# Fewer idle matmuls, one multiplication on another engine, and a new order in a two-layer transformer

**Profiler page.** How to read it: one execution, slowest core, us unless ns; L and a number is a source line. 1 busy time by engine, 2 the same in 40 slices (tenths; PEclk the granted TensorE clock), 3 DMA queues, 4 the chain that set the end, 5 groups by cost and what they waited for, 6 DMA issues and landing times. The chain is left out here.

```text
span 369.1 us, 10847 instructions; the slowest of 8 cores (368.0 to 369.1 us)
## 1 busy us (share of the span) xinstructions
PE 348.4 (94%) x4056; PEld 303.3 (82%) x4056; DVE 282.6 (77%) x1067; ACT 250.0 (68%) x794; POOL 186.5 (51%) x230
## 2 busy tenths in 40 slices
PE   8899999999999999998999899999996898999993
PEld 6888987999799988887887787887885688899972
DVE  2498875866895588866376896698899987999883
ACT  3646747675768669783378999899889964244433
POOL 5002346032535433676554478775788733574724
PEclk9999999999999999999999999999999999999998
DMA  6965710300050153000002001020010000000002
GB/s 172 321 191 116 175 65 2 88 3 2 2 115 3 37 136 87 3 2 3 2 0 60 2 13 35 2 60 4 2 37 12 3 2 1 0 2 0 16 28 73
DMA packets 12628, 17.28 MB, mean 47 GB/s; under 512 B 1568, under 2 KB 9760, under 8 KB 12192
## 3 DMA queue, kind: packets, MB, share of 16 engines
q1 hardware_dynamic: 12576, 16.59, 17.3%
HBM read 10.03 MB, written 1.05 MB: 30 GB/s over the span
## 5 line engine op out<-in xcount | busy, mean ns | idle before, releaser
L391 POOL TENSOR_TENSOR a_probs<-a_probs,a_inv 128x512 f32<-128x512 f32 x32 | 35.4, 1116 | 84.2 <-DVE a_inv L669 84.2
L461 ACT ACTIVATE a_probs<-a_scores,a_negmax 128x128 f32<-128x128 f32 x128 | 49.8, 395 | 11.9 <-DVE a_negmax L202 11.9
L1806 ACT ACTIVATE c_probs<-c_scores,c_negmax 128x128 f32<-128x128 f32 x128 | 49.7, 394 | 0.4 <-DVE c_negmax L202 0.3
L1681 POOL TENSOR_TENSOR c_probs<-c_probs,c_inv 128x512 f32<-128x512 f32 x32 | 33.6, 1061 | 11.5 <-DVE c_inv L2003 11.5
L202 DVE CUSTOM_DVE_ANT_0 c_scores<-c_score,masks 128x128 f32<-128x128 f32 x128 | 28.9, 284 | 5.5 <-PE c_score L2465 3.5
L202 DVE CUSTOM_DVE_ANT_0 a_scores<-a_score,masks 128x128 f32<-128x128 f32 x128 | 28.9, 285 | 4.2 <-ACT a_probs L461 2.0
L487 ACT COPY a_probsT<-a_trans 128x512 f32<-128x512 f32 x32 | 18.4, 582 | 9.7 <-PE a_trans L975 7.9
L461 ACT ACTIVATION_READ_ACCUMULATOR a_probs<-a_scores,a_negmax 128x1 f32 x128 | 24.6, 192 | 0.0
L1806 ACT ACTIVATION_READ_ACCUMULATOR c_probs<-c_scores,c_negmax 128x1 f32 x128 | 24.6, 192 | 0.0
L2465 PE MATMUL c_score<-c_kT,c_q 64*64 64x128 f32 x512 | 17.7, 275 | 3.5 <-DVE c_negmax L202 3.5
L3093 PE MATMUL d_down<-d_w,d_hT 128*128 128x256 f32 x84 | 19.4, 381 | 0.9 <-DVE x L3359 0.9
(11 more groups left out here) (316 smaller groups left out, 1237.4 us busy)
## 6 DMA issues: line engine op xcount, KB each, us to landing
a_v_shifted<-a_v SPq DMA_DIRECT2D x6, 512.0 KB, 4.8
a_staged<-L_attn_w_qkv SPq DMA_DIRECT2D x5, 512.0 KB, 11.3
c_v_shifted<-c_v SPq DMA_DIRECT2D x12, 128.0 KB, 2.3
x<-L_attn_x SPq DMA_DIRECT2D x4, 256.0 KB, 9.5
a_staged_o<-L_attn_w_out SPq DMA_DIRECT2D x2, 512.0 KB, 14.0
out<-x SPq DMA_DIRECT2D x8, 128.0 KB, 1.7
d_rows<-L_ffn_w_down SPq DMA_DIRECT2D x1, 704.0 KB, 10.5
d_rows<-L_ffn_w_gate SPq DMA_DIRECT2D x1, 640.0 KB, 6.0
```

The source lines that it names most:

```text
L391: nc.gpsimd.tensor_tensor(e[:], e[:], inv[:, j % 2, k, :].unsqueeze(2).to_broadcast([P, QUAD, 2 * W]), ALU.mult).then_inc(normed, 1)
L461: last = nc.scalar.activation(E[j % 2][k][:, u, :], Sm[k][:, u, :], ACT.Exp, bias=negmax[:, k, u:u + 1], scale=-1.0, accum_out=sums[:, j % ...
L1681: nc.gpsimd.tensor_tensor(e[:], e[:], inv[:, j, k, :].unsqueeze(2).to_broadcast([P, QUAD, 2 * W]), ALU.mult).then_inc(normed, 1)
L1806: last = nc.scalar.activation(E[j][k][:, u, :], Sm[k][:, u, :], ACT.Exp, bias=negmax[:, k, u:u + 1], scale=-1.0, accum_out=sums[:, j, k, u ...
```

**Starting point.**

| what | value |
|---|---|
| time, median of 3 runs | 370.67 us (370.43 to 371.09) |
| time of the profiled execution | 370.82 us |
| span of its slowest core | 369.1 us |
| TensorE matmul busy | 348.4 us, 94% |
| TensorE weight load busy | 303.3 us, 82% |
| VectorE busy | 282.6 us, 77% |
| ScalarE busy | 250.0 us, 68% |
| GpSimd busy | 186.5 us, 51% |

**Reference program.**

```python
x = layernorm(x + windowed_attention(x))          # 16 heads of 64, window 64         (phase a)
x = layernorm(x + sqrt((x @ cos(theta + tn))**2
                     + (x @ sin(phi + pn))**2))   # "phases"                          (phase b)
x = layernorm(x + gated_local_and_latent_attention(x))  # 16 heads of 16, 64 latents  (phase c)
x = layernorm(x + fp4_ffn(x))                     # hidden size 704                   (phase d)

def fp4_linear(x, w):      # both operands are quantised in blocks of 16
    scale = max(|x| over the block) / 6
    q = nearest_of_fp4_grid(x / scale) * scale
    return q @ quantised(w).T
h = silu(fp4_linear(x, w_gate)) * fp4_linear(x, w_up)
y = fp4_linear(h, w_down)
```

**Patch.**

- h_quantised of tile 6 (the last but one of phase d) moves from GpSimd's stream to VectorE's, which had the function already.
- Of TensorE's calls that issue idle matmuls, idle(At(0)), idle(At(1)) and idle(At(2)) (16, 8 and 20), eight keep_busy of 8, one of 14 and one of 6 go. Left are 16 and 14 about the first transposes, 14 and idle(LAST) (8, moved to the end) at the end of phase a, and 8 at the start of c.
- The calls of all engines stand in another order in phases a, c and d. No call is added.

The diff, cut to the calls that go, the moved multiplication and an example of the reordering of each phase:

```diff
--- before.py
+++ after.py
                 pe.wait_ge(ident_set, 1)
                 fill(At(0), "x", 0)
-                idle(At(0))
                 fill(At(0), "q", 0)
...
                 turn(At(1), 0, 1)
-                project(At(0), 3, 1)
-                scores(At(1), 2)
                 fill(At(2), "q", 0)
                 fill(At(2), "q", 1)
-                idle(At(1))
-                mix(At(1), 0, 0)
-                mix(At(1), 0, 1)
                 fill(At(2), "q", 2)
                 turn(At(1), 1, 0)
+                fill(At(2), "q", 3)
                 scores(At(1), 3)
+                project(At(0), 3, 1)
+                fill(At(2), "k", 0)
+                mix(At(1), 0, 0)
...
-                scores(At(2), 3)
-                idle(At(2))
-                turn(At(2), 1, 0)
...
                 mix(LAST, 1, 0)
                 mix(LAST, 1, 1)
-                keep_busy(nc, spare, ident, 8)
+                turn(LAST, 2, 0)
+                turn(LAST, 2, 1)
...
                 turn(LAST, 3, 0)
                 turn(LAST, 3, 1)
-                idle(LAST)
                 mix(LAST, 2, 1)
                 mix(LAST, 3, 0)
-                keep_busy(nc, spare, ident, 8)
                 keep_busy(nc, spare, ident, 14)
                 mix(LAST, 3, 1)
                 project(LAST, 3, 0)
                 project(LAST, 3, 1)
-                keep_busy(nc, spare, ident, 14)
+                idle(LAST)
...
                 fill(At(0), "x", 0)
-                keep_busy(nc, spare, ident, 6)
-                keep_busy(nc, spare, ident, 8)
                 keep_busy(nc, spare, ident, 8)
                 fill(At(0), "q", 0)
                 fill(At(0), "l", 0)
                 fill(At(0), "k", 0)
-                keep_busy(nc, spare, ident, 8)
+                late_transposes(At(2))
+                late_transposes(At(3))
                 fill(At(0), "s", 0)
-                late_transposes(At(2))
-                keep_busy(nc, spare, ident, 8)
-                keep_busy(nc, spare, ident, 8)
-                keep_busy(nc, spare, ident, 8)
-                keep_busy(nc, spare, ident, 8)
                 scores(At(0), 0, first=True)
-                late_transposes(At(3))
...
                 h_over(At(6))
                 h_quantised(At(5))
-                h_quantised(At(6))
+                root(At(1))
                 root(At(2))
...
                 h_up_half(0)
+                h_plus(At(6))
                 h_largest_half(0)
-                residual(At(3))
+                h_minus(At(6))
+                h_quantised(At(6))
+                variance(At(1))
                 statistics(At(2))
```

More of the change, by code:

```diff
@@ L401, in _ @@
                 nc.gpsimd.memset(Vs[:, 0, :], 0.0)
-                phases.set_constants(pool)
+                others.gpsimd(pool)
                 build_window_masks(nc, pool, masks, mask_step, mask_settled)
-                others.gpsimd(pool)
+                ffn.zeros(pool)
                 norm(At(0), 0, 0)
                 norm(At(0), 0, 1)
-                ffn.zeros(pool)
                 norm(At(0), 1, 0)
@@ L449, in _ @@
                 overlay.projections_low(pool)
-                root(At(LAST.n - 1), 1)
+                root(LAST, 0)
+                phases.set_constants(pool)
                 phases.deviation(pool, At(0))
-                root(LAST, 0)
-                others.late_gpsimd(pool, q_proj, 4 * GROUPS_ALL)
             @block.scalar
@@ L510, in phase_highs @@
                     phases.highs(act)
+                fill(At(0), "x", 0)
                 high(0)
-                fill(At(0), "x", 0)
                 high(1)
@@ L516, in _ @@
                 fill(At(0), "q", 0)
+                fill(At(0), "q", 1)
                 high(3)
-                fill(At(0), "q", 1)
+                fill(At(0), "q", 2)
                 high(4)
-                fill(At(0), "q", 2)
+                fill(At(0), "q", 3)
                 high(5)
-                fill(At(0), "q", 3)
                 high(6)
@@ L580, in _ @@
                 probs_out(At(1), 2, 1)
+                ffn.step_sizes(act, 0, 1)
+                phases.sines(act)
                 attention_high(At(1), 2, 0)
-                exps(At(2), 0, 1)
+                attention_high(At(1), 2, 1)
                 probs_out(At(1), 3, 0)
+                exps(At(2), 1, 0)
                 probs_out(At(1), 3, 1)
-                phases.sines(act)
-                attention_high(At(1), 2, 1)
+                probs_out(At(2), 0, 0)
                 attention_high(At(1), 3, 0)
+                fill(At(3), "x", 0)
@@ L588, in _ @@
+                ffn.step_sizes(act, 1, 0)
                 attention_high(At(1), 3, 1)
-                fill(At(3), "x", 0)
-                exps(At(2), 1, 0)
+                probs_out(At(2), 0, 1)
                 exps(At(2), 1, 1)
+                exps(At(2), 2, 0)
                 fill(At(3), "q", 0)
+                exps(At(2), 2, 1)
                 fill(At(3), "q", 1)
-                probs_out(At(2), 0, 0)
                 fill(At(3), "q", 2)
-                probs_out(At(2), 0, 1)
-                exps(At(2), 2, 0)
@@ L598, in _ @@
-                exps(At(2), 2, 1)
-                ffn.step_sizes(act, 1, 0)
-                phase_highs()
[L601 to L606, removed]
+                fill(At(3), "q", 3)
+                probs_out(At(2), 1, 0)
+                attention_high(At(2), 0, 0)
+                attention_high(At(2), 0, 1)
@@ L639, in _ @@
                 exps(LAST, 3, 0)
-                probs_out(LAST, 2, 0)
                 exps(LAST, 3, 1)
                 phases.root(act, At(0), sq_sum[0])
+                probs_out(LAST, 2, 0)
                 probs_out(LAST, 2, 1)
+                square(At(1), 0)
                 attention_high(LAST, 2, 0)
-                square(At(1), 0)
                 probs_out(LAST, 3, 0)
-                ffn.step_sizes(act, 2, 1)
[L648 to L653, removed]
+                probs_out(LAST, 3, 1)
+                attention_high(LAST, 2, 1)
+                square(At(1), 1)
+                attention_high(LAST, 3, 0)
+                attention_high(LAST, 3, 1)
+                phases.root(act, At(1), sq_sum[1])
+                ffn.step_sizes(act, 2, 1)
                 phases.normalise(act, At(0))
@@ L714, in residual @@
                     nc.vector.tensor_tensor(X[at.n][:, t, :], outB, X[at.n][:, t, :], ALU.add).then_inc(added, 1)
+                fill(At(0), "x", 0)
+                others.vector(dve)
                 low(0)
-                fill(At(0), "x", 0)
                 low(1)
@@ L721, in _ @@
                 low(4)
+                fill(At(0), "k", 0)
                 low(5)
-                fill(At(0), "k", 0)
                 fill(At(0), "k", 1)
+                fill(At(0), "k", 2)
                 low(6)
-                fill(At(0), "k", 2)
                 fill(At(0), "k", 3)
@@ L737, in _ @@
                 fill(At(1), "x", 0)
+                maximum(At(0), 1, 0)
                 low(8)
-                maximum(At(0), 1, 0)
                 maximum(At(0), 1, 1)
+                maximum(At(0), 2, 0)
+                inverse(At(0), 1, 0)
+                maximum(At(0), 2, 1)
                 phases.angles(dve)
                 phases.turns_off(dve, 0)
-                inverse(At(0), 1, 0)
+                inverse(At(0), 1, 1)
+                fill(At(1), "k", 0)
+                maximum(At(0), 3, 0)
@@ L744, in _ @@
+                fill(At(1), "k", 1)
                 phases.turns_off(dve, 1)
[L745 to L751, removed]
+                attention_low(At(0), 0, 0)
                 maximum(At(0), 3, 1)
                 inverse(At(0), 2, 0)
+                fill(At(1), "k", 2)
+                attention_low(At(0), 0, 1)
@@ L754, in _ @@
                 inverse(At(0), 2, 1)
-                phases.turns_off(dve, 2)
-                attention_low(At(0), 0, 0)
-                attention_low(At(0), 0, 1)
+                fill(At(1), "k", 3)
                 attention_low(At(0), 1, 0)
                 attention_low(At(0), 1, 1)
-                fill(At(1), "k", 3)
-                fill(At(1), "v", 0)
+                phases.turns_off(dve, 2)
                 inverse(At(0), 3, 0)
+                inverse(At(0), 3, 1)
+                maximum(At(1), 0, 0)
@@ L763, in _ @@
+                maximum(At(1), 0, 1)
+                residual(At(0), 0)
                 ffn.scales(dve, 0)
[L764 to L768, removed]
+                maximum(At(1), 1, 0)
                 attention_low(At(0), 2, 0)
                 attention_low(At(0), 2, 1)
+                maximum(At(1), 1, 1)
                 inverse(At(1), 0, 0)
-                inverse(At(1), 0, 1)
@@ L773, in _ @@
[L773 to L778, removed]
-                fill(At(2), "x", 0)
+                fill(At(1), "v", 0)
+                fill(At(1), "v", 1)
+                attention_low(At(0), 3, 0)
+                ffn.rounds(dve, 0, 0)
```

(234 more changed lines are left out.)

632 lines of the change are left out of this document (293 added, 339 removed).

**Outcome.** Run time went down by 2.3%.

The kernel takes 362.39 us (360.99 to 362.50, 4 runs) against 370.71 us in the same session: a ratio of 0.9766, 95% interval 0.9741 to 0.9792, that is 8.3 us faster. In some executions of these kernels some cores ran at a lower granted clock (0.81 to 0.92 in place of 0.98 or more) and took some 15 to 45 us longer; the times given here leave those executions out.

A forecast was written before the change was run, and what follows sets the result against it. The prediction took TensorE as the limit in the first attention phase and the VectorE, GpSimd and ScalarE chain between the phases; 3.0 + 0.7 + 0.2 = 3.9 us gave 366.8 us, range 362.5 to 371.3 us (8 chances in 10).

The forecast's parts named there:

- Phase a, forecast at 3.0 us: First attention phase, TensorE the limit: removing 36 idle matmuls, busy 4.5 us together, counted at two thirds, 3 us.
- the other moves: Remaining reordered calls: they change which ready work goes first; given nothing.
- can also have filled a wait: First attention phase: idle matmuls may fill a wait there anyway, so two thirds of 4.5 us counted.
- Between the phases, forecast at 0.7 us: 170 to 190 us: VectorE, GpSimd and ScalarE chain sets the end; removal mostly becomes waiting; 0.7 us with the new order.
- The forecast for both places together, 3.7 us: First attention phase, 3.0 us, and between the phases, 0.7 us: gains counted there.
- The multiplication, moved to VectorE and forecast at a gain of 0.2 us: End of kernel: 1.39 us on GpSimd, estimated 1.0 us on VectorE, which has the longest queue; gain 0.2 us.
- The clock, named as the way to a slower kernel: Near 180 us: TensorE's waiting may halve its clock for some 10 us of work, costing 5 us or more; slower 0.20.

**Why the prediction was right in its direction and half as large as the change.**

**The main cause.** Order and idle matmuls work together; idle matmuls are the calls of idle and keep_busy, whose results nobody reads. In the old order most of those that the change removes stood in waits, so taking them out alone gave 2.8 us (367.54 us against 370.31 us in that session). The new order has these waits no longer (in phase a none is listed for TensorE from 30 to 166 us), and all 188 idle matmuls in it made 10.8 us more than the 60 that are left (373.19 against 362.39 us, from two sessions). In phase a, from the first score matmul to the last output projection, the median of the eight cores took 146.6 us (old order, many idle matmuls), 145.7 (old, few), 147.1 (new, many) and 141.4 us (new, few). The last is shorter than the third by 5.6 us; before the change 32 idle matmuls in a row started one every 0.112 us, and the 52 removed in this stretch come to 52 x 0.112 = 5.8 us. In phase c, up to the first product of phase d, the same four are 126.8, 125.6, 129.0 and 124.1 us. Which engine's new order takes the waits away was not separated. At one place VectorE's can be seen to have a part in it: with the old order and few idle matmuls TensorE waited 1.59 us for low parts of the attention output that VectorE made behind the next layer's residual sum; after the change that sum stands earlier in VectorE's stream, and no wait is listed there.

**Phase a, forecast at 3.0 us from 36 idle matmuls, each at two thirds of its busy time.** The step that failed is to price the idle matmuls by themselves and to give the other moves nothing. The old order with fewer of them in phase a (74 taken out) took 369.07 us, 1.2 us less, not 3: TensorE then waited 4.1 us from 30 to 172 us, where it had waited 0.2 us. With phase a new in both parts, the cores whose clock stayed up were 7.05 us shorter. So the moves that were given nothing decide the price: from the first score to the last projection the removal brought 0.9 us without them and 5.6 us with them. Before, TensorE was shown as busy for the whole stretch because matmuls that compute nothing count as busy. The forecast's sentence that they "can also have filled a wait" was the right doubt; it called for asking what the next real matmul needed and when that came, not for a fixed share.

**The number of them.** The forecast counted 36 in phase a; the change takes 74 out there. The 16 ahead of the first projections cost 0.4 us at most where they were: the first score came at 24.3 us with them and 23.9 to 24.1 us without them in the old order, and at 22.5 us with and 22.9 us without them in the new one. What came earlier there, 1.4 us, came from the order. The 16 taken out at 163 to 168 us and the 6 at the end of the phase were not counted at all.

**Between the phases, forecast at 0.7 us,** because leaving idle matmuls out there would mostly turn busy time into waiting. Phase c became 2.7 us shorter on the median core, and the way from a to c 0.7 us. Without its 54 idle matmuls (54 x 0.112 = 6.0 us) phase c gained 1.4 us in the old order, as that reason has it, and 4.9 us in the new one, where it fails. The forecast for both places together, 3.7 us, is not far from the 2.8 us that the removal gave alone, but in part by luck, since two errors offset: phase a gave 1.2 us of it and not 3.0, the start of phase c about 1.5 us and not 0.7.

**The multiplication, moved to VectorE and forecast at a gain of 0.2 us.** Right that it is small. It took 0.892 us on VectorE (1.0 had been estimated) and 1.387 us on GpSimd, and with it put back on GpSimd the kernel took 361.07 us, no loss.

**The clock, named as the way to a slower kernel.** It did not fall at the start of phase c, where it had been feared: the granted clock is 1.00 from 160 to 190 us on all eight cores with the idle matmuls gone. It fell later, at the end of c, on some cores. Four windows of TensorE on core 3, the slowest after (length, busy, clock):

```profile
276.00:280.00 4.00, 2.57 (x54) 1.00 0.00 0
280.00:284.00 4.00, 2.58 (x46) 1.00 0.03 6
284.00:288.00 4.00, 3.40 (x48) 0.77 0.00 0
288.00:292.00 4.00, 3.46 (x48) 0.81 0.00 0
```

and on core 4 of the same execution:

```profile
276.00:280.00 4.00, 3.23 (x52) 1.00 0.00 0
280.00:284.00 4.00, 2.37 (x57) 1.00 0.01 2
284.00:288.00 4.00, 4.00 (x89) 1.00 0.02 4
288.00:292.00 4.00, 3.16 (x22) 1.00 0.00 0
```

Core 3 reaches the first product of phase d at 293.1 us, core 4 at 290.2 us and the median core at 290.6 us. All eight cores say the same: phase c took 123.4 to 123.5 us on the four whose clock stayed, and 124.8, 125.1, 126.1 and 125.1 us on cores 1, 2, 3 and 5, whose clock fell. The time is that of the slowest core, so about 2.4 us (360.8 against 358.4 us) of what the median core gained is lost there; before, the slowest core stood 0.9 us above the median one. That would explain why the two halves, 7 us with phase a alone new and 2.6 us with c and d alone new, add up to more than 8.3 us. Whether the lower clock is the whole of the delay is not shown: in the profiled execution with the multiplication back on GpSimd no core's clock fell there, seven cores took 123.4 to 123.5 us for phase c, and one still took 124.5.

The Trainium skill, page "Perfetto Trace Analysis", section "Optimization Strategies", gives it as the goal to keep the matmul engine at high utilisation. This case agrees only if idle matmuls are left out of the count: TensorE's busy share went from 94% to 93% while the kernel became 2.3% faster; without the idle matmuls it went from 88% to 91%.

**What to carry to other kernels.**

An engine that executes fillers looks saturated; subtract them, and ask at each one when the input of the next real instruction came, before calling the stretch bound by that engine. Fillers and order have to be changed together: a filler in a wait is free (16 of them taken out of one wait brought 0.1 us), and the same filler costs its full pace once the order has taken that wait away. A wait can go because other work runs ahead of it or because the engine waited for gets there earlier, so look at all streams. Where the time is that of the slowest of several cores, read the stretches on all cores and take the median, since a single core's clock or loads can hide the effect.

**What the runs showed of the hardware.**

- Idle bf16 matmuls of 256 columns are listed at 0.273 us each, but 32 in a row started one every 0.112 us at a granted clock of 1.00 (2.4 GHz). The listed length of one is no price; the pace is.
- The granted clock fell on cores 1, 2, 3 and 5 between 280 and 292 us (0.57 to 0.81 over 4 us, a mixture of the two levels) and stayed at 1.00 on cores 0, 4, 6 and 7, which ran the same program in the same execution. On core 5 TensorE had been busy 3.22 and 2.37 of 4 us before it (276 to 284 us), and on core 4, where it did not fall, 3.23 and 2.37. Before the change the same happened on one core of eight, core 7 (0.62 from 280 to 284 us). The Trainium skill, page "TensorE: Matmul & The Clock Gate", section "What's actually happening", says that the lower level is the default and that activity releases the clock. The fall after a thinly used stretch agrees with it; why it came on core 5 and not on core 4, with nearly the same busy times, stays open.
- With the idle matmuls ahead of the first projections taken out in the old order, the slowest core started these projections 2.2 us earlier than before (7.4 against 9.6 us) and had its first score 0.9 us later (25.4 against 24.5 us): the second to sixth pieces of the weights landed 0.4 to 1.5 us later on that core. On the median core the first score came 0.4 us earlier.
